# Turning the quantised weights on TensorE instead of by DMA transpose, in a chain of eight transformer sublayers

### What is the reference?

```python
def quantize_weight(w):
    scale = jnp.maximum(jnp.max(jnp.abs(w), axis=-1, keepdims=True) / QMAX, 1e-08)   # QMAX = 7
    return jnp.clip(jnp.round(w / scale), -8.0, 7.0) * scale
xq = quantize_act(x)                                  # x normalised, 8*112 rows of 1024
wq = quantize_weight(w_gate_up)                       # 8192 x 1024
gate_up = jnp.einsum('bsh,oh->bso', xq, wq)
gate, up = (gate_up[..., :INTER], gate_up[..., INTER:])   # INTER = 4096
h = matmul_hadU(jax.nn.silu(gate) * up, had_scale)
hq = quantize_act(h)
wdq = quantize_weight(w_down)                         # 1024 x 4096
out = jnp.einsum('bsi,oi->bso', hq, wdq)

# the attention before it (x: 112 queries, ctx: 375 keys, 32 heads, 8 KV heads, per batch of 8)
q = (query @ Wq); k = (key @ Wk); v = (key @ Wv)
probs = softmax(einsum('bhqd,bhkd->bhqk', q, k) * scale)
return einsum('bhqk,bhkd->bhqd', probs, v) @ Wo
```

### Which lines change?

VectorE rounds a quarter of a unit into a bf16 tile instead of an fp8 one. At each w item TensorE turns this tile with eight 128 x 128 transposes into one PSUM bank (bank 7, in one place 6), and ScalarE copies the bank into the fp8 codes. The codes are stored straight from that tile; the DMA transpose and its tile are gone. Codes now lie in whole blocks of 128 columns, so the feed-forward stage reads contiguous columns instead of every other one, in its weights as in the activations that it turns.

```diff
--- before.py
+++ after.py
@@ -1633,9 +1633,8 @@
         kT, v = s_.sb("kT", [P, 2, 2, CTX]), s_.sb("v", [CT, 2, CTILES, DKV])
         pr, pT = s_.sb("probs", [Q, 2, 4, CTX]), s_.sb("probsT", [CT, CTILES, 4, Q])
         nmax, rsum = s_.sb("nmax", [Q, 2, 4]), s_.sb("rsum", [Q, 2, 4])
-        raw, flip = s_.sb("raw", [P, 2, 4 * D]), s_.sb("flip", [P, 16, P], BF16)
-        spare_code = spare["wu1T"][:].rearrange("p k n -> p (k n)")
-        code, pairs = (spare_code.bitcast(dt).rearrange("p (s n) -> p s n", s=2) for dt in (FP8, BF16))
+        raw, rounded = s_.sb("raw", [P, 2, 4 * D]), s_.sb("rounded", [P, 2, D], BF16)
+        code = spare["wu1T"][:].rearrange("p k n -> p (k n)").bitcast(FP8).rearrange("p (s n) -> p s n", s=2)
         scale, rscale, part = s_.sb("scale", [P, 2, 4]), s_.sb("rscale", [P, 2, 4]), s_.sb("part", [P, 4])
         CH = 114
         idx, point, hi, turned_numbers = (raw[:, 0, i * D:(i + 1) * D] for i in range(4))
@@ -1644,7 +1643,7 @@
         idx_loaded, numbers_ready, numbers_stored = (s_.sem(n) for n in ("idx_loaded", "numbers_ready", "numbers_stored"))
         raw_loaded = [s_.sem(f"raw_loaded{i}") for i in range(2)]
         code_stored = [s_.sem(f"code_stored{i}") for i in range(2)]
-        raw_free, code_ready, code_turned = s_.sem("raw_free"), s_.sem("code_ready"), s_.sem("code_turned")
+        raw_free, rounded_ready, code_ready = s_.sem("raw_free"), s_.sem("rounded_ready"), s_.sem("code_ready")
         norm = Norm(s_, 1)
         x_loaded = [s_.sem(f"x_loaded{i}") for i in range(2)]
         x_stored = [s_.sem(f"x_stored{i}") for i in range(2)]
@@ -1676,6 +1675,8 @@
         def bank(t, g):
 
             kind, n, i = t
+            if kind == "w":
+                return 6 if (g % QUADS, i) == (7, 2) else 7
             if kind == "y":
                 return 6 + i
             if g < 0:
@@ -1689,7 +1690,7 @@
             def uses(items):
                 for item in items:
                     t = at(item, g)
-                    if t is None or t[0] == "w" or (not isinstance(item, str) and item[1] > 0):
+                    if t is None or (not isinstance(item, str) and item[1] > 0):
                         continue
                     if t[0] == "zT":
                         order.extend([(("zT", t[1], i), 4 + 2 * i) for i in range(2)])
@@ -1731,11 +1732,7 @@
 
             def coded(u):
                 sp.wait_ge(code_ready, u + 1)
-                if u >= 1:
-                    sp.wait_ge(code_stored[(u - 1) % 2], (u - 1) // 2 * 32 + 32)
-                sp.dma_start_transpose(flip[:], pairs[:, u % 2, :]).then_inc(code_turned, 16)
-                sp.wait_ge(code_turned, 16 * (u + 1))
-                sp.dma_start(codes[wall_row(u)], flip[:].rearrange("p t r -> p (t r)").bitcast(U32)).then_inc(code_stored[u % 2], 16)
+                sp.dma_start(codes[wall_row(u)], code[:, u % 2, :].bitcast(U32)).then_inc(code_stored[u % 2], 16)
                 sp.dma_start(scales[wall_row(u)], scale[:, u % 2, :]).then_inc(code_stored[u % 2], 16)
 
             def normal(n):
@@ -1805,10 +1802,15 @@
                     if t is None:
                         continue
                     kind, n, i = t
-                    if kind == "w":
-                        continue
                     if kind == "o":
                         output(n)
+                    elif kind == "w":
+                        pe.wait_ge(rounded_ready, 4 * n + i + 1)
+                        pe.wait_ge(turns.free(t), turns.count(t, 0))
+                        o = turns.tile(t)[:].bitcast(BF16)
+                        for k in range(KC):
+                            mm = pe.transpose(o[:, k * P:(k + 1) * P], rounded[:, i % 2, k * P:(k + 1) * P], C.identb[:])
+                        mm.then_inc(turns.full(t), 1)
                     elif kind == "k":
                         if n == 0:
                             pe.wait_ge(early.loaded["ctx0"], 16)
@@ -1891,11 +1893,22 @@
             def do(items, g):
                 for item in items:
                     t = at(item, g)
-                    if t is None or t[0] == "w" or (not isinstance(item, str) and item[2] < KC):
+                    if t is None or (not isinstance(item, str) and item[2] < KC):
                         continue
                     kind, n, i = t
                     if kind == "o":
                         output(n)
+                    elif kind == "w":
+                        slot = n % 2
+                        if i == 0 and n >= 2:
+                            act.wait_ge(code_stored[slot], n // 2 * 32)
+                        act.wait_ge(turns.full(t), turns.count(t, 0))
+                        o = code[:, slot, :].rearrange("p (k i c) -> p k i c", i=4, c=P)[:, :, i, :] if n % 3 < 2 else \
+                            code[:, slot, i * D:(i + 1) * D].rearrange("p (k c) -> p k c", c=P)
+                        act.copy(o, turns.tile(t)[:].bitcast(BF16).rearrange("p (k c) -> p k c", c=P), saturate=False)\
+                           .then_inc(turns.free(t), 1)
+                        if i == 3:
+                            act.drain().then_inc(code_ready, 1)
                     elif kind == "k":
                         empty(t, kT[:, n % 2, i, :], turns.tile(t)[:, 0:CTX])
                         act.drain().then_inc(k_ready, 1)
@@ -1987,10 +2000,13 @@
                 dve.drain()
 
             def rounding(u, i):
-                dve.tensor_scalar(code[:, u % 2, i * D:(i + 1) * D], raw[:, u % 2, i * D:(i + 1) * D], MAGIC, 7.0, ALU.subtract, ALU.min, saturate=False)
+                if 4 * u + i >= 2:
+                    t = ("w", u, i - 2) if i >= 2 else ("w", u - 1, i + 2)
+                    dve.wait_ge(turns.full(t), turns.count(t, 0))
+                dve.tensor_scalar(rounded[:, i % 2, :], raw[:, u % 2, i * D:(i + 1) * D], MAGIC, 7.0, ALU.subtract, ALU.min)\
+                   .then_inc(rounded_ready, 1)
                 if i == 3:
                     dve.drain().then_inc(raw_free, 1)
-                    dve.sem_inc(code_ready, 1)
 
             def rounded_for(items, g):
                 for item in items:
@@ -2129,10 +2145,6 @@
         first_table = Turns(banks, [("table", 0)], 1)
         block = ctx.enter_context(nc.Block())
 
-        def every_other(c):
-
-            return slice(c // 2 * 2 * P + c % 2, (c // 2 + 1) * 2 * P, 2)
-
         def rounds(eng, sequence):
 
 
@@ -2190,7 +2202,7 @@
                 pe.wait_ge(ahead.free(t), ahead.count(t, b))
                 o = ahead.tile(t)[:].bitcast(BF16)
                 for k in range(KC):
-                    mm = pe.transpose(o[:, k * P:(k + 1) * P], q[:, every_other(k)], C.identb[0:P, 0:P])
+                    mm = pe.transpose(o[:, k * P:(k + 1) * P], q[:, k * P:(k + 1) * P], C.identb[0:P, 0:P])
                 mm.then_inc(ahead.full(t), 1)
 
                 t = "sx"
@@ -2210,8 +2222,8 @@
                         for i in range(G):
                             f = G * j + i
                             for k in range(KC):
-                                c = (f % 4 * 4 + k // 2) * 2 * P + k % 2
-                                mm = pe.matmul(ahead.tile(t)[:, i * P:(i + 1) * P], wgu[:, u0 + f // 4, c:c + 2 * P - 1:2], qT[:, k, :],
+                                c = (k * 4 + f % 4) * P
+                                mm = pe.matmul(ahead.tile(t)[:, i * P:(i + 1) * P], wgu[:, u0 + f // 4, c:c + P], qT[:, k, :],
                                                start=(k == 0), stop=(k == KC - 1))
                         mm.then_inc(ahead.full(t), 1)
 
@@ -2234,7 +2246,7 @@
                     pe.wait_ge(behind.free(t), behind.count(t, b))
                     o = behind.tile(t)[:].bitcast(BF16)
                     for c in range(8):
-                        mm = pe.transpose(o[:, c * P:(c + 1) * P], hq[:, every_other(8 * i + c)], C.identb[0:P, 0:P])
+                        mm = pe.transpose(o[:, c * P:(c + 1) * P], hq[:, (8 * i + c) * P:(8 * i + c + 1) * P], C.identb[0:P, 0:P])
                     mm.then_inc(behind.full(t), 1)
 
             def down(b, i):
@@ -2245,7 +2257,7 @@
                 pe.wait_ge(behind.free(t), behind.count(t, b))
                 pe.sem_inc(passed, 1)
                 for c in range(NF):
-                    mm = pe.matmul(behind.tile(t)[0:P, :], hqT[:, c, :], wd[:, 4 * i:4 * i + 4, every_other(c)],
+                    mm = pe.matmul(behind.tile(t)[0:P, :], hqT[:, c, :], wd[:, 4 * i:4 * i + 4, c * P:(c + 1) * P],
                                    start=(c == 0), stop=(c == NF - 1))
                 mm.then_inc(behind.full(t), 1)
 
@@ -2292,7 +2304,7 @@
                 for c in range(NF):
                     if i == 0 and c % 8 == 0:
                         pe.wait_ge(hqT_part, c // 8 + 1)
-                    mm = pe.matmul(tail.tile(t)[0:P, :], hqT[:, c, :], wd[:, 4 * i:4 * i + 4, every_other(c)],
```

(1 more changed line is left out.)

### What did one profiled run look like?

How to read it: one execution, slowest core, us unless ns; L and a number is a source line. 1 busy time by engine, 2 the same in 40 slices (tenths; PEclk the granted TensorE clock), 3 DMA queues, 4 the chain that set the end, 5 groups by cost and what they waited for, 6 DMA issues and landing times. The chain is left out here.

```text
span 2970.4 us, 50445 instructions
## 1 busy us (share of the span) xinstructions
PE 2681.3 (90%) x18990; PEld 1856.6 (63%) x18994; DVE 1951.3 (66%) x3482; ACT 1071.0 (36%) x2425; POOL 451.2 (15%) x514
## 2 busy tenths in 40 slices
PE   7999999999998489997878999999877999878898
PEld 4665665766755288885645555555557888656664
DVE  5546546455452877665667878778637888967774
ACT  2433433333323333321323444444435555312222
POOL 0110101101101210000002222222212332300000
PEclk9999999999999789997878999999989999988999
DMA  6110101101100655555374445555160001434421
GB/s 261 49 35 14 36 13 48 36 13 48 36 6 18 241 164 138 149 149 163 115 226 140 146 142 160 167 161 147 43 214 16 23 23 44 121 122 178 172 89 38
DMA packets 153848, 304.70 MB, mean 103 GB/s; under 512 B 84017, under 2 KB 107217, under 8 KB 144137
## 3 DMA queue, kind: packets, MB, share of 16 engines
q1 hardware_dynamic: 127144, 229.90, 24.0%
q0 software_dynamic: 19376, 57.14, 6.5%
q10 hardware_dynamic: 7120, 15.01, 1.8%
HBM read 246.37 MB, written 43.04 MB: 97 GB/s over the span
## 5 line engine op out<-in xcount | busy, mean ns | idle before, releaser
L1958 POOL TENSOR_SCALAR grouped_probs<-grouped_probs,grouped_rsum 112x375 f32<-112x375 f32 x256 | 159.4, 640 | 623.7 <-DVE grouped_rsum L2009 623.7
L1572 DVE TENSOR_REDUCE latent_nmax<-bank 112x1 f32<-112x487 f32 x128 | 85.1, 665 | 246.7 <-PE bank L1437 239.2
L2214 PE MATMUL bank<-ffn_qT,gather_whole 128*128 128x128 bf16 x3584 | 209.3, 221 | 17.9 <-DVE ffn_gs L2458 6.7
L2214 PEld LDWEIGHTS bank<-ffn_qT,gather_whole 128*128 128x128 fp8e4 x3584 | 205.4, 99 | 22.6 <-issue 21.3
L1920 ACT ACTIVATE grouped_probs<-bank,grouped_nmax 112x375 f32<-112x375 f32 x256 | 143.1, 572 | 135.0 <-DVE grouped_nmax L2005 135.0
L1360 POOL TENSOR_SCALAR latent_probs<-latent_probs,latent_rsum 112x487 f32<-112x487 f32 x128 | 87.8, 686 | 637.7 <-DVE latent_rsum L1577 637.7
L1397 PEld LDWEIGHTS bank<-latent_hT,latent_wq 128*128 128x128 f32 x1536 | 175.3, 192 | 7.3 <-issue 7.1
L1397 PE MATMUL bank<-latent_hT,latent_wq 128*128 128x112 f32 x1536 | 175.1, 275 | 0.0
L2397 POOL TENSOR_TENSOR ffn_h<-ffn_sl,ffn_us 128x512 f32<-128x512 f32 x56 | 126.3, 2257 | 282.3 <-ACTq L2340 282.3
L1375 PE MATMUL bank<-latent_wv,latent_hT 128*125 128x384 f32 (+1 forms) x512 | 168.7, 491 | 0.0
L1426 PE MATMUL bank<-latent_wo,latent_oT 128*112 128x512 f32 x384 | 167.4, 592 | 0.0
(11 more groups left out here) (417 smaller groups left out, 5457.5 us busy)
## 6 DMA issues: line engine op xcount, KB each, us to landing
grouped_raw<-L_weights SPq DMA_DIRECT2D x24, 2048.0 KB, 8.5
points_spread<-numbers SPq DMA_DIRECT2D x16, 912.0 KB
codes<-grouped_flip SPq DMA_DIRECT2D x24, 512.0 KB, 2.6
latent_hT<-ctxT SPq DMA_DIRECT2D x8, 1500.0 KB
plain_ctxT<-ctxT POOLq DMA_DIRECT2D x8, 1500.0 KB
plain_ctx<-ctx POOLq DMA_DIRECT2D x8, 1500.0 KB
grouped_ctx<-ctxT SPq DMA_DIRECT2D x8, 1500.0 KB, 7.7
gather_whole<-numbers SPq DMA_DIRECT2D x12, 912.0 KB
```

Source lines behind the costliest of these rows:

```text
L1958: pool.tensor_scalar(pr[:, g % 2, j, :], pr[:, g % 2, j, :], rsum[:, g % 2, j:j + 1], 1.0, ALU.mult, ALU.mult)\
L2214: mm = pe.matmul(ahead.tile(t)[:, i * P:(i + 1) * P], wgu[:, u0 + f // 4, c:c + 2 * P - 1:2], qT[:, k, :], start=(k == 0), stop=(k == KC - 1))
```

### How fast was the old version?

| | before |
|---|---|
| median of 3 runs | 2966.99 us (2965.24 to 2972.02) |
| profiled execution, its own time | 2972.02 us |
| span of its profile | 2970.4 us |
| mean granted clock | 0.952 |
| TensorE busy | 2681.3 us (90%) |
| VectorE busy | 1951.3 us (66%) |
| ScalarE busy | 1071.0 us (36%) |
| GpSimd busy | 451.2 us (15%) |
| codes stored from the turned tile | 24 times 512 KB |
| attention stage of the change | about 1490 to 2190 us of the span |
| feed-forward stage that uses the codes | about 2190 to 2570 us |

### What happened to the run time?

Change in run time: +0.57%.

| | before | after |
|---|---|---|
| median | 2966.99 us (2960.18 to 2972.02) | 2981.25 us (2979.58 to 2990.45) |
| ratio | 1 | 1.0057, 95% interval 1.0038 to 1.0078 |
| profiled execution, its span | 2970.4 us | 2986.8 us |
| mean granted clock | 0.952 | 0.960 |
| TensorE busy | 2681.3 us | 2704.1 us |

The change makes the kernel slower by 14.3 us at the medians, 16.4 us between the two profiles. The forecast was slower by 37 us. The ratio is taken over more runs than the medians of five: 14 of the kernel after, with a median of 2984.5 us, and 19 of the kernel before, with 2967.15 us.

The account below looks back on a forecast made before the run. The prediction took TensorE to bound the attention stage and summed 2967 us + 43 for transpose groups - 3 for the start - 3 for contiguous reads to about 3004 us, range 2978 to 3020.

Parts of the forecast that it names:

- the DMA transposes held nothing up in the batches: Attention stage: TensorE is the limit, busy 75.91 us of 80, DMA share 0.53, so removing DMA transposes frees nothing there.
- the start gets some 3 us back: Attention start: VectorE's 8.00 us wait for a stored unit may end some 3 us sooner without the DMA transpose.
- The cost of the 84 groups that were taken to count: Attention stage: 84 of 96 transpose groups in TensorE's queue add 40 to 48 us; the sum takes 43.
- the gaps: Attention batches: about 1 us a batch of the new groups goes into TensorE's gaps, such as 0.25 and 0.35 us.
- the new waits: Attention batches: waits for ScalarE to empty bank 7 and for VectorE's rounding add some 1 us a batch.
- The price: Eight transposes on TensorE: 0.57 us at the next stage's 71 ns each, 0.47 us at its products' 58 ns.
- The start and the last part: Attention's ends: eight groups fit the start's 8.96 us softmax wait, four the last batch's room; the start may gain 3 us.
- the strides cost nothing: Feed-forward stage: strided operands are not slow, 55 against 58 ns per 128 columns, weight loads 99 against 98 ns.
- The 3 us that the forecast gave this term: Feed-forward stage: contiguous reads save at most 3 us, subtracted in the sum; 15 us or more if strides do cost.
- ScalarE's copies fit into its idle time: Attention stage: ScalarE's 96 new copies of 1.0 us each fit into its idle half.

### Why the forecast had the direction and missed the size

**Main cause.** The kernel is slower because TensorE, which sets the pace of the attention stage, got 96 groups of eight bf16 transposes into its queue: twenty in the start and the first batch (batch 0), twelve in each of the six batches after it, four in the last part. With no turning at all (no DMA transposes either) the stage takes 686.1 us, with it on TensorE 708.6; the medians are 2958 and 2981 us. The groups fill 96 x 0.45 = 43 us of TensorE's queue, and only 22.5 us of that reach the end; the rest went into waits of TensorE and into stretches that ran at the lower clock before. The removed DMA transposes give back 3.6 us, from 689.7 to 686.1, in the start and the first batch.

**That the DMA transposes held nothing up in the batches: right.** Without them, and with nothing in their place, batches 1 to 6 take 477.6 us, exactly as before, although the DMA share of the first of them falls from 0.53 to 0.39. That the start gets some 3 us back was right too (3.6 us).

**The cost of the 84 groups that were taken to count, 40 to 48 us with the gaps and the new waits cancelling: this is the step that failed.** Three things in it were mis-sized.

- The price. It was taken from busy time in another stage, 58 to 71 ns a transpose, 0.47 to 0.57 us a group. Put between two unchanged products the group moves the second by 0.45 us, 56 ns a transpose. For 84 groups that is 38 us, not 43. The Trainium skill ("TensorE: Matmul & The Clock Gate", "Wait — 56ns, not 53.3ns?") has 55.6 ns from start to start for products of 128 columns at full clock; this trace agrees, with 56 ns for the transposes.
- The gaps. The forecast set 1 us a batch for them, from short ones such as 0.25 and 0.35 us in the timeline, and 1 us a batch for new waits against them. The list of waits of TensorE for six whole batches has 24.5 us, 4.1 a batch. The largest, 2.14 us, comes once a batch, in its first step: the step's products are short, while VectorE must still scale a unit of weights, find four maxima and round a quarter before it empties the first bank. The kernel before, TensorE's waits from 1619.9 to 2097.5 us (total, times, longest), and the row of that step:

```profile
PE bank L1851 <- DVE grouped_probsT L2017: 18.7, 18, 2.1
PE bank L1865 <- ACTq L1929: 4.3, 6, 0.7
PE bank L1798 <- ACT grouped_qT L591: 1.5, 6, 0.2
```

```profile
1708.48 0.69 PE L1851 MATMUL bank<-const_ident,grouped_probs 112*125 112x112 f32 x4 [2.14 <-DVE grouped_probsT L2017]
```

  The kernel after, from 1621.5 to 2121.8 us:

```profile
PE bank L1812 <- DVE grouped_rounded L2006: 9.5, 12, 0.9
PE bank L1812 <- ACT grouped_qT L591: 4.7, 6, 0.8
PE bank L1867 <- issue: 2.2, 6, 0.4
PE bank L1812 <- DVE mem_x L2042: 1.0, 2, 0.5
```

  This list leaves out the shortest gaps: the six windows less TensorE's busy time give 24.5 us of idle time before and 18.7 after. The old waits were filled, and new ones for the rounding and for bank 7 came up, about 3 us a batch instead of the forecast's 1. Net 5.8 us were gained, where the forecast had nothing.
- The clock, for which the forecast had no term. Before, two of these six batches ran at a granted clock of 0.98 and took 80.7 us, 1.6 more than the others; after, all six ran at 1.00. That is 3 us. In both of these batches the granted clock was 0.50, the lower of its two levels (1.2 GHz, the other is 2.4), right behind the wait of 2.14 us: from 1630 to 1632 us and from 1868 to 1870. Behind the same wait of the other four it stayed at 1.00. The kernel with no turning has the same two drops, and none of the four kernels with transposes on TensorE has one in these batches.

  Together: 72 groups x 0.45 = 32.4 us, less 5.8 of idle time and 3 of clock, leaves 23.6; the six batches grew by 22.7 us (477.6 to 500.3). Twelve groups of such a batch cost 3.8 us, not 6.2.

**The start and the last part, forecast at about +3 and 0 us: they came out at +0.9 and -4.7 us.** Twenty groups in the start and batch 0 cost 4.5 us (124.0 us without turning, 128.5 with it), half of their 9.0. TensorE's waits for the first softmax and for VectorE took in some 2 us there, and the granted clock of batch 0 rose from 0.82 to 0.90. In the last part of the kernel before, the granted clock fell at the end of one wait of 5.95 us: it was 0.50 from 2104 to 2109 us, 0.53 from there to 2114 and 1.00 behind that:

```profile
2105.41 1.18 PE L1851 MATMUL bank<-const_ident,grouped_probs 112*125 112x112 f32 x4 [5.95 <-DVE grouped_probsT L2017]
...
2110.12 5.44 PE L1798 MATMUL bank<-grouped_wo,grouped_oT 128*112 128x512 f32 x8
...
2121.76 3.69 PE L1798 MATMUL bank<-grouped_wo,grouped_oT 128*112 128x512 f32 x8
...
2160.96 15.92 PE L1798 MATMUL bank<-grouped_wo,grouped_oT 128*112 128x512 f32 x32 [0.41 <-ACTq L1934]
```

Eight equal products take 5.44 us there, the first part of them at the lower clock, and 3.69 at full clock. In the kernel after, a group of transposes stands in this wait:

```profile
2127.27 0.62 PE L1812 MATMUL bank<-const_identb,grouped_rounded 128*128 128x128 bf16 x8 [3.48 <-DVE grouped_rounded L2006]
...
2133.58 4.31 PE L1795 MATMUL bank<-grouped_wo,grouped_oT 128*112 128x512 f32 x8
...
2181.47 13.99 PE L1795 MATMUL bank<-grouped_wo,grouped_oT 128*112 128x512 f32 x32 [0.41 <-ACTq L1947]
```

The granted clock is 0.50 here too, but only from about 2128 to 2135 us. The same products take 4.31 us, and the closing 32 take 13.99 instead of 15.92. The Trainium skill ("TensorE: Matmul & The Clock Gate", "HAM oscillation — how this bites in real kernels") says that long idle gaps of TensorE throw it back to the lower clock, so that the next products run slow; this trace agrees, with the 5.95 us wait and the 5.44 us behind it. The 84.5 us came again in the kernel with no turning, and 79.7 in the one with strided reads kept, so the difference repeats. Not all of the 4.7 us belongs to the groups, though: with the same groups but shorter copies on ScalarE the clock of this part was 0.85 instead of 0.95, and it took 82.7 us; with every group doubled it took 83.3. Which of these runs meets the lower clock near the end is not settled; about 3 us hang on it. In all the stage grew by 18.9 us (689.7 to 708.6); the part of the program behind it took 3.2 us less, which is within its spread of 781.7 to 793.3 us over the six kernels' profiles.

**That the strides cost nothing: right.** With every other column read again the kernel took 2983 us against 2981, and its 3584 products spanned 359.1 us in both. The 3 us that the forecast gave this term are not there: the products' busy time went from 209.3 to 207.3 us, but the kernel with no turning, which reads contiguously too, has the span of the kernel before (361.5 us). The Trainium skill ("TensorE: Matmul & The Clock Gate", "Weight-path perf modes — Fast Weight Load (FWL) and DoubleRow") describes the fast weight load as working on packed or strided columns; the trace agrees: a contiguous fp8 load of the kernel after took 98 ns on the average, and one with every other column read again 98 as well.

**That ScalarE's copies fit into its idle time: right.** With copies of one block in eight six batches took 499.3 us instead of 500.3.

### What carries over to other kernels?

Read the price of an operation to be put into a queue as the distance from start to start between unchanged neighbours, not as a duration or a busy mean from another stage. Before multiplying it by a count, sum the waits of the bounding engine over whole periods of the schedule: here an engine that was 95% busy had 4.1 us of waits in each batch of 79 us, one of them 2.14 us in a step that a look at a few steps had missed. Waits filled with work can also spare the lower clock behind them, as two of the six 2.14 us waits here show; list the stretches where the granted clock is below 1.00 before summing.

### What did the runs show of the hardware?

Eight bf16 transposes of 128 x 128 on TensorE cost 0.45 us in the middle of fp32 products, 56 ns each, while each is listed with 221 ns. The Trainium skill ("TensorE: Matmul & The Clock Gate", "Part 4: PE-mode transpose") has about 275 ns for one in a kernel; here the listed duration was 221 ns and the added time a quarter of it.

Taking away 24 DMA transposes of 512 KB each lowered the DMA share of the first whole batch from 0.53 to 0.39 and changed none of six batches by more than 0.1 us.
